# Fewer semaphore signals from TensorE in the edge tiles of a graph layer

## The diff under test

One semaphore now signals all nine transposes of a tile's records, the ninth going to a bank of its own (a half of the z buffer of odd groups, hence the new wait on `prod_done`). The first two encodes of a tile raise `z_ready` together, by 2, at the second. `collect` raises nothing any more except in the last tile; `finish` and the reuse of `msg` are ordered by other signals that come later on TensorE.

```diff
+                RT9 = bank[3].bitcast(BF16)[:, 0:P]
...
-                                    gate(pool, rec_turned, 2 * t, passed)
+                                    gate(pool, rec_turned, t, passed)
...
-                        def turn(t, b):
+                        def turn(t, b, upto):
                             after(pe, ld_rec[b], 8 * (t - b) + 16)
                             after(pe, rec_ready, 2 * t)
+                            if upto is not None:
+                                after(pe, prod_done, upto)
                             for k in range(GMAX - 1):
-                                mm = pe.transpose(RT[:, P * k:P * k + P], recb[:, b, P * k:P * k + P], ident_bf[:])
-                            mm.then_inc(rec_turned, 1)
-
-                        def turn_last(t, b):
-                            pe.transpose(RT[:, 0:P], recb[:, b, P * (GMAX - 1):P * GMAX], ident_bf[:]).then_inc(rec_turned, 1)
-                            after(pe, rec_ready, 2 * t + 2)
+                                pe.transpose(RT[:, P * k:P * k + P], recb[:, b, P * k:P * k + P], ident_bf[:])
+                            pe.transpose(RT9, recb[:, b, P * (GMAX - 1):P * GMAX], ident_bf[:]).then_inc(rec_turned, 1)
+
+                        def first_two(t, b, before):
+                            for k in range(2):
+                                after(pe, rec_ready, 2 * t + 1 + k)
+                                encode(b, k, before)
...
-                            mm.then_inc(z_ready, 1)
-
-                        def collect(b, k, before):
+                            if k == 1:
+                                mm.then_inc(z_ready, 2)
+                            elif k > 1:
+                                mm.then_inc(z_ready, 1)
+
+                        def collect(b, k, before, last=False):
...
-                            mm.then_inc(acc_done, 1)
+                            if last:
+                                mm.then_inc(last_done, 1)
...
-                                turn(t + 1, 1 - b)
-                                after(pe, rec_ready, 2 * t + 3)
-                                for k in range(2):
-                                    encode(1 - b, k, upto)
-                                turn_last(t + 1, 1 - b)
+                                turn(t + 1, 1 - b, upto)
+                                first_two(t + 1, 1 - b, upto)
...
                         def turned(t, b):
-                            after(act, rec_turned, 2 * t + 1)
+                            after(act, rec_turned, t + 1)
                             act.copy(recT[:, b, 0:GMAX - 1, :].rearrange("p k e -> p (k e)"), RT).then_inc(rec_ready, 1)
-                            after(act, rec_turned, 2 * t + 2)
-                            act.copy(recT[:, b, GMAX - 1, :], RT[:, 0:P]).then_inc(rec_ready, 1)
+                            act.copy(recT[:, b, GMAX - 1, :], RT9).then_inc(rec_ready, 1)
...
-                        def weigh(b, k, before):
-                            if k >= MR:
-                                after(v, acc_done, before + k - MR + 1)
+                        def weigh(b, k, before, last=False):
+                            if last and k >= MR:
+                                after(v, last_done, k - MR + 1)
...
-                        def finish(t, b, upto):
+                        def finish(t, b):
                             after(v, st_oo[b], 8 * (t - b))
-                            after(v, acc_done, upto)
+                            if is_at(t, 0):
+                                after(v, rec_turned, 3)
+                            else:
+                                after(v, g_mm, t)
```

More of the change, by code:

```diff
@@ L776, in gps_kernel @@
                     sem(s, eb) for s in ("staged", "rec_turned", "rec_ready", "z_ready", "prod_done", "red_done"))
-                al_ready, exp_ready, msg_ready, acc_done, oo_ready, c_soft, hbuf_clear = (
-                    sem(s, eb) for s in ("al_ready", "exp_ready", "msg_ready", "acc_done", "oo_ready",
+                al_ready, exp_ready, msg_ready, last_done, oo_ready, c_soft, hbuf_clear = (
+                    sem(s, eb) for s in ("al_ready", "exp_ready", "msg_ready", "last_done", "oo_ready",
                                          "c_soft", "hbuf_clear"))
@@ L953, in tile @@
                             for k in range(2):
-                                collect(b, k, before)
+                                collect(b, k, before, is_last(t))
                             def further(k):
                                 with pe.If(n > k):
-                                    collect(b, k, before)
+                                    collect(b, k, before, True)
                                     if k + 1 < GMAX:
@@ L987, in _ @@
                                   skip_group_check=True).then_inc(zero_ready, 1)
[L988 to L992, removed]
+                        turn(0, 0, None)
+                        first_two(0, 0, None)
                         n0 = groups_of(pe, 0)
@@ L1118, in tile @@
                                 factor(t - 1)
-                                finish(t - 1, 1 - b, before)
+                                finish(t - 1, 1 - b)
                             if not is_last(t):
@@ L1138, in further @@
                                     with v.If(n > k):
-                                        weigh(b, k, before)
+                                        weigh(b, k, before, True)
                                         if k + 1 < GMAX:
@@ L1152, in tile @@
                             if is_last(t):
-                                finish(t, b, upto)
+                                finish(t, b)
                             else:
```

## What the kernel has to compute

```python
# graph attention: the part in which the change lies
h = (x @ W.T).reshape(n, 8, 32)
enc = relu(edge_attr @ edge_W.T + edge_b).reshape(-1, 8, 32)
alpha = einsum('ehd,hd->eh', h[src], a_src) + einsum('ehd,hd->eh', h[dst], a_dst) \
        + sum(enc * h[dst], axis=-1)
alpha = where(alpha >= 0, alpha, 0.2 * alpha)
ex = exp(alpha - segment_max(alpha, dst)[dst])
attn = ex / maximum(segment_sum(ex, dst)[dst], 1e-10)
out = segment_sum(h[src] * attn[..., None], dst).reshape(n, 256) + bias
# linear attention (q, k squares, kv sums) over the same nodes, then
x = x + out + mix
x = x + ffn_top2_of_8(layernorm(x))
```

## Baseline

| | us |
|---|---|
| time, median of three runs (lowest to highest) | 3099.45 (3095.68 to 3117.27) |
| profiled execution: its own time | 3081.28 |
| its span in the profile | 3079.5 |
| PE busy | 2031.5 (66%) |
| DVE busy | 1504.8 (49%) |
| ACT busy | 592.9 (19%) |
| POOL busy | 1263.9 (41%) |

### Profiler output for the unedited kernel

How to read it: one execution, slowest core, us unless ns; L and a number is a source line. 1 busy time by engine, 2 the same in 40 slices (tenths; PEclk the granted TensorE clock), 3 DMA queues, 4 the chain that set the end, 5 groups by cost and what they waited for, 6 DMA issues and landing times. The chain is left out here.

```text
span 3079.5 us, 34173 instructions
## 1 busy us (share of the span) xinstructions
PE 2031.5 (66%) x8548; PEld 1529.4 (50%) x8606; DVE 1504.8 (49%) x3056; ACT 592.9 (19%) x1504; POOL 1263.9 (41%) x1251
## 2 busy tenths in 40 slices
PE   5894546564555565555555555655559999999996
PEld 3672334342333343333333333544448888888885
DVE  7855656565656676555666556555421121222221
ACT  3541111111111111111110100222222222222221
POOL 5165445454454455545555553155422222222221
PEclk8996667676676687766777767766579999999998
DMA  7463333333333333333333332244322222222224
GB/s 238 160 218 103 96 94 94 88 96 94 90 96 91 95 103 97 99 94 93 98 93 90 98 100 63 88 146 129 110 73 62 62 38 62 62 36 63 63 36 107
DMA packets 170257, 293.97 MB, mean 95 GB/s; under 512 B 30330, under 2 KB 128740, under 8 KB 169380
## 3 DMA queue, kind: packets, MB, share of 16 engines
q0 software_dynamic: 71312, 179.36, 22.7%
q1 hardware_dynamic: 83468, 87.27, 9.1%
q10 hardware_dynamic: 15368, 26.22, 2.5%
HBM read 217.79 MB, written 81.35 MB: 97 GB/s over the span
## 5 line engine op out<-in xcount | busy, mean ns | idle before, releaser
L843 POOL DMA_INDIRECT hbuf<-table,recb x847 | 805.4, 951 | 772.2 <-issue 591.3
L907 PE MATMUL psum<-msg,ident 128*128 128x256 f32 x1840 | 455.8, 399 | 75.3 <-DVE msg L1093 67.1
L1082 DVE SCALAR_TENSOR_TENSOR prod<-psum,hd 128x1024 f32<-128x1024 f32 x230 | 281.0, 1222 | 424.0 <-PE psum L898 276.4
L907 PEld LDWEIGHTS psum<-msg,ident 128*128 128x128 f32 x1840 | 368.5, 202 | 166.4 <-DVE msg L1093 85.8
L898 PE MATMUL psum<-ew,recT 128*128 128x512 bf16 x403 | 164.2, 511 | 420.2 <-ACT recT L1016 280.2
L1532 POOL DMA_INDIRECT acc<-yo,id_now x104 | 161.6, 1554 | 635.0 <-DVE yo L1805 607.8
L1595 PE MATMUL psum<-f_xT,fw 128*128 128x256 f32 x1664 | 378.5, 386 | 29.8 <-issue 14.6
L1605 PE MATMUL psum<-fw,hT 128*128 128x256 f32 x1664 | 367.8, 379 | 0.0
L1595 PEld LDWEIGHTS psum<-f_xT,fw 128*128 128x128 f32 x1664 | 321.1, 194 | 80.1 <-issue 19.1
L1605 PEld LDWEIGHTS psum<-fw,hT 128*128 128x128 f32 x1664 | 312.1, 190 | 40.3
L898 PEld LDWEIGHTS psum<-ew,recT 128*128 128x128 bf16 x460 | 50.8, 121 | 523.1 <-ACT recT L1016 292.3
(11 more groups left out here) (324 smaller groups left out, 2401.9 us busy)
## 6 DMA issues: line engine op xcount, KB each, us to landing
xr<-xs SPq DMA_DIRECT2D x53, 260.0 KB, 2.6
hbuf<-table,recb POOLq DMA_INDIRECT x847
fw<-in_w ACTq DMA_DIRECT2D x12, 1024.0 KB, 7.3
table<-tab SPq DMA_DIRECT2D x49, 136.0 KB
hd<-hperm ACTq DMA_DIRECT2D x49, 136.0 KB
recs<-rec ACTq DMA_DIRECT2D x3, 2216.0 KB
xnd<-xn SPq DMA_DIRECT2D x49, 128.0 KB
xrow<-xnd SPq DMA_DIRECT2D x49, 128.0 KB
```

Source lines behind the costliest of these rows:

```text
L843: pool.indirect_dma_start(hbuf[:, b, s, :], None, table, bass.IndirectOffsetOnAxis(ap=rec_i[:, b, s, REC // 2 - 1:REC // 2], axis=0)).then ...
L907: mm = pe.matmul(AC[:, 0:C], ident[:], msg[:, k % MR, s, :], start=(k == 0 and s == 0), stop=False, skip_group_check=True)
L1082: v.scalar_tensor_tensor(out=prod[:, k % 2, :, :], in0=Z[k % 2], scalar=0.0, in1=bc(hd[:, b, 0:C], 1, GS), op0=ALU.max, op1=ALU.mult).then ...
```

## Forecast, written ahead of the run

No engine was taken as full: waits on TensorE's late signals bound the edge stage. 6.8 us off a tile, over 48 tiles 326 us, gave 3099 - 326 = 2773; expected 2775 us, between 2680 and 2910.

## Measured

Slower: a run takes 0.89% more time than it did.

The changed kernel took 3128.15 us (median of 12 runs, 3119.86 to 3140.19) against 3102.35 us for the kernel before (12 runs, 3086.39 to 3118.32): a ratio of 1.0089, 95% interval 1.0064 to 1.0113. By the ratio it is slower by some 28 us, by the medians by 26 us, where 326 us less was forecast.

The account below looks back on a forecast made before the run.

Parts of the forecast that it names:

- VectorE waits for late signals of TensorE, not for late work: Edge stage: VectorE's idle time, 9.0 us a tile before the scores and 3.1 before the finish, read as late signals.
- signals queue behind those raised before them: TensorE's signals, those of the collects among them, seem to queue; the change takes 6.7 of 14.4 out of each tile.
- 4 us would come off the first score's wait, 1.5 off later ones and 2.5 off the finish: VectorE's waits in each tile: these savings, less 1.2 us added, make 6.8 us, a tile of about 28 us.
- the ninth transpose's round trip: From the ninth transpose's end to its copy, TensorE holding back the projection: 4.0 us, removed by the change.
- the pairing adds about 1.2 us: Start of a tile: the first score waits for two encodes and the small copy, about 1.2 us added.
- The way to the other side: Lateness belongs to each signal by itself, not their number; only the added 1.2 us counts: 3157 us, slower given 0.04.

## Afterwards

### Why the prediction was wrong

The main cause of the measured outcome: the changed kernel is slower because the first score of a tile now waits for two encodes in place of one, and nothing else in the change moves the time by more than 0.3%. With the first two encodes signalled one by one again and all the rest of the change kept, the kernel took 3071.44 us against 3070.38 for the kernel before (ratio 1.0003); with the pairing alone on the kernel before, the ratio was 1.0067, that of the whole change 1.0089. That the change gained nothing against this has its own cause: TensorE's signals are late because of GpSimd's indirect gathers, as the one run with plain DMAs in their place shows, and not because there are many signals.

- That VectorE waits for late signals of TensorE, not for late work: right in the main. ScalarE's large copy of the transposed records, which waits for the transposes' signal, started a median of 7.3 us behind them before the change and 10.9 us after it, with ScalarE free. But in 15 of 45 tiles (4 to 48 of 49, counted from 0) of the kernel before the eight transposes were themselves spread over 1.9 to 11.8 us in place of 0.6, so that a part of it was late work.
- That signals queue behind those raised before them: this is the step that failed, and 8 us a tile hung on it. A queue was read from one figure of delay in two timelines and never set against what let the signals go. With 4.7 more signals a tile put back into the changed kernel, its ratio was 1.0072 against 1.0089 and the delay 10.4 against 10.9 us. With the indirect gathers replaced by as many plain DMAs of the same number of bytes, the delay was 0.1 us and the kernel took 2506.57 us against 3070.38. In 30 of 45 tiles of the changed kernel the signal came when GpSimd's burst of gathers had ended, 3.4 to 4.9 us behind the start of its last one, and in 28 of the 30 the finish and the copy, which wait for different signals, started together; what lets the signals go in the other tiles is open.
- That 4 us would come off the first score's wait, 1.5 off later ones and 2.5 off the finish: none of it came. In tiles 4 to 23 the release is set by GpSimd, so what TensorE has ready sooner only waits longer. The delay behind the last transpose grew from 7.3 to 10.9 us, but from the first transpose to the copy, a stretch that their spreading does not shorten, it went from 10.5 to 12.0 us (medians). The wait before the finish rose from 139.9 to 299.5 us in 1550 us of the edge stage, but the finish and the copy are let go within 0.1 us of each other, and the finish (0.42 us) is done before the first z: there it is off the path.
- That the ninth transpose's round trip costs 4.0 us: it was read from one tile. The median over all tiles was 0.01 us from its end to its signal; only a quarter had 4 us or more.
- That the pairing adds about 1.2 us: the mechanism was right and the size was near. From the copy to the first score it was 2.14 us and is now 2.99 us, 0.85 us more. It lies on the loop behind the release (copy, encode, score, weighing, GpSimd's next burst). In tiles 4 to 23 it is paid nearly in full: 31.79 to 31.95 us a tile in three kernels that have it, 30.97 and 31.16 us in two that do not. Past tile 23 the profiles show no such order, and over the whole kernel 21 to 28 us of the 41 us arrive.
- The way to the other side that the prediction named, a lateness that does not depend on the number of signals so that only the added wait counts, was right about the number of signals and about the time going up; it was given 3157 us and next to no chance (0.04 for slower). It was not right in full: the lateness does not belong to each signal by itself, for signals raised at different times came together, and of the 58 us that it added 28 came. The traces of the kernel before could have raised it: finish and copy starting within 0.15 us of each other, 4.3 us behind the last gather, contradict a queue that serves one signal after another. The idle time of VectorE was real, but that an engine waits for a signal doesn't yet say that the signal's sender is what is slow.

### What to carry to other kernels

Before a wait is shortened, find the event that ends it. Line up, over several tiles, the end of the wait with everything that other engines do: if waits on different signals end together, a shared event is likely to let them go, and then neither fewer signals nor earlier ones gain anything. Behind such a release an added wait is on the path, so a signal there should be raised at the first piece of work that someone can use and not be merged with the next. Where an engine's indirect gathers stand against another engine's signals, the start of the burst is worth moving: one added wait of GpSimd, before the gathers of the third and later groups of a tile, made the changed kernel 1.7% faster. It has a price too. The tiles up to 23 became 5.6 us shorter each and those behind 2.2 us longer, so a wait that only the former have is the next thing to try; it was not tried.

### What the runs showed of the hardware

- Back-to-back indirect gathers on GpSimd (one every 1.25 us, 128 rows of 1088 bytes) hold back signals that TensorE raises during the burst: 10 to 15 us in the changed kernel's bursts of 13 to 18, with release 3.4 to 4.4 us behind the start of the last gather (to 4.9 us in its longer bursts). A signal that VectorE raised in such a burst, at 718.40 us, was acted on by TensorE 0.06 us later, while an encode's signal raised at 714.91 was held until 727.57. As many plain DMAs of GpSimd, of the same 128 rows each time, did not do it (0.1 us, one run).
- How far into a burst a signal is raised does not settle whether it is held. In the run where GpSimd waited for the transposes, signals up to about 7 us into the burst came at once, and one at 11 us was held. In the kernel before, 22 of 23 signals of the transposes that were raised 3.3 to 5.2 us into a burst were held, many of them for 6 to 8 us with the gathers running on; in the changed kernel 14 of 15 such. What decides it was not tried.
- TensorE's own small matmuls can slow down in a held stretch. The transposes of the kernel before were issued about 2.1 us apart in 15 of 45 tiles. In the run where GpSimd waited for the transposes, other small matmuls came 2.1 us apart around the start of the burst's last DMA at 723.51 (start us, us; idle before):

```profile
721.88 0.16 PE L941 MATMUL psum<-ones,kn 128*128 128x1 f32 x1
...
723.98 0.16 PE L941 MATMUL psum<-ones,kn 128*128 128x1 f32 x1 [1.94 <-issue]
...
726.07 0.16 PE L943 MATMUL psum<-ones,k 128*128 128x1 f32 x1 [1.93 <-issue]
```

- The Trainium skill, "Perfetto Trace Analysis", section "Tensor Engine Instruction (MATMUL, LD_WEIGHTS)", says that a matmul's reported end is an estimate and that its signal is pushed only when PSUM has acknowledged the write. By that, a delay behind the end could be work that the record does not show. The traces here do not decide it. In the run without indirect gathers the copy started at most 0.1 us behind the reported end in every tile, so there was no such work there; but under the gathers TensorE's matmuls were seen 2.1 us apart, so some of the delay may be work that has not ended and not a signal on its way.
- How the indirect gathers reach TensorE's signals, through a shared path or through TensorE's issue, is open; that it is the indirect gathers and not the number of their bytes is shown, by the one run with plain DMAs, in which the rows were also no longer scattered.
